# The head of a routed layer kernel: passes placed later among the blocks, loads three ahead, weight splits moved

### Which function is being tuned?

```python
x = x + 0.5 * ffn(layernorm(x))
x = x + attention(layernorm(x))     # 16 heads of 8; the scores are dim x dim products
x = x + 0.5 * ffn(layernorm(x))

def ffn(x):                         # E = 8 experts, K = 2 chosen, hidden 512
    logits = x @ gate_w + gate_b
    top_w, top_i = top_k(logits, 2)
    combine = softmax(top_w) at the two chosen experts, 0 at the others
    for e in range(8):
        out += combine[:, e] * (gelu(x @ w1[e] + b1[e]) @ w2[e] + b2[e])
    return out + gelu(x @ ws1 + bs1) @ ws2 + bs2     # a shared expert for all tokens
```

### What does the change do?

The passes of chunks 0 to 3 begin 4 half steps later, those of chunks 4 to 7 also 4 later, and those of row 2 begin 6, 5, 4 and 3 later. The first step of the walk is now n = -6 where it was -8. So `up` of block 0 stands between the passes of chunks 0 and 1. Expert splits move 4 half steps later for the first, 2 for the next four and 1 for the rest; the bias split moves 3 later. SyncE loads three blocks ahead in steps before the seventh, then catches up to five. No computation is added or left out.

```diff
--- before.py
+++ after.py
@@ -31,6 +31,8 @@
 RING = 4
 STAGED = 4
 AHEAD = 5
+HEAD_AHEAD = 3
+HEAD_STEPS = 7
 PER_GROUP = 4
 
 
@@ -44,7 +46,7 @@
          ("R", 5), ("S", 3, 0, 8))
 
 
-START = ((-12, -8, -4, 0), (10, 18, 26, 34), (48, 60, 72, 84), (112, 124, 136, 148), (187, 195, 203, 211), (219, 227, 237, 244))
+START = ((-8, -4, 0, 4), (14, 22, 30, 38), (54, 65, 76, 87), (112, 124, 136, 148), (187, 195, 203, 211), (219, 227, 237, 244))
 
 FIRST_FFN = dict(stats1=-4, norm1=0, turn1=1, split=1, low=1, gate=1, route=2, gate_tanh=2, rank=3, take_ranks=3, slots=4, weights=4,
                  count=5, table=5, share=2)
@@ -57,8 +59,8 @@
 PLANS = (FIRST_FFN, SECOND_ROUTE, MIDDLE, MIDDLE, LAST, LAST)
 
 
-EXPERT_AT = (-12, -7, -5, -3, -1, 2, 4, 6, 8)
-BIAS_AT = -10
+EXPERT_AT = (-8, -5, -3, -1, 1, 3, 5, 7, 9)
+BIAS_AT = -7
 
 
 SENDS = (("f", 0, 0), ("f", 0, 1), ("f", 0, 2), ("f", 0, 3), ("f", 1, 0), ("f", 1, 1), ("f", 1, 2), ("f", 1, 3), ("g", 2, 0),
@@ -453,15 +455,19 @@
                     if EXPERT_AT[n - STAGED] + 1 == h:
                         load_expert(n)
 
+            loaded = 0
             for n in range(FIRST_STEP, LAST_STEP):
                 parts(2 * n)
-                if 0 <= n < TOTAL and routed(n) and opens_group(n + AHEAD):
+                until = min(n + (HEAD_AHEAD if n < HEAD_STEPS else AHEAD) + 1, TOTAL)
+                early = any(opens_group(m) for m in range(loaded, until))
+                if 0 <= n < TOTAL and routed(n) and early:
                     store_block(n)
-                if 0 <= n + AHEAD < TOTAL:
-                    if opens_group(n + AHEAD) and BLOCKS[n + AHEAD][1] == 0:
+                while loaded < until:
+                    if opens_group(loaded) and BLOCKS[loaded][1] == 0:
                         sp.wait_ge(zero_ready, 16 * len(GROUPS))
-                    load_block(n + AHEAD)
-                if 0 <= n < TOTAL and routed(n) and not opens_group(n + AHEAD):
+                    load_block(loaded)
+                    loaded += 1
+                if 0 <= n < TOTAL and routed(n) and not early:
                     store_block(n)
                 parts(2 * n + 1)
```

### Where does the old version spend its time?

How to read it: one execution, slowest core, us unless ns; L and a number is a source line. 1 busy time by engine, 2 the same in 40 slices (tenths; PEclk the granted TensorE clock), 3 DMA queues, 4 the chain that set the end, 5 groups by cost and what they waited for, 6 DMA issues and landing times.

```text
span 933.8 us, 28785 instructions
## 1 busy us (share of the span) xinstructions
PE 815.9 (87%) x9547; PEld 722.7 (77%) x9578; DVE 659.1 (71%) x1902; ACT 547.8 (59%) x1256; POOL 568.0 (61%) x543
## 2 busy tenths in 40 slices
PE   2477899999549999999989999997999999999992
PEld 2355689998449898989767778897898899899771
DVE  6885976778156888787588789887866646566674
ACT  3544476785426767667644656665766666666540
POOL 3577707665772377642448774775070777777775
PEclk9967999999869999999999999998999999999996
DMA  7935435576424464634443343553443676689632
GB/s 223 285 103 126 137 75 136 141 163 153 121 60 121 100 146 109 136 93 106 117 92 89 80 123 94 117 123 88 92 113 107 152 152 150 158 188 184 151 106 82
DMA packets 232794, 118.87 MB, mean 127 GB/s; under 512 B 141586, under 2 KB 223313, under 8 KB 232657
## 3 DMA queue, kind: packets, MB, share of 16 engines
q1 hardware_dynamic: 216270, 83.44, 37.2%
q0 software_dynamic: 16384, 33.59, 14.6%
HBM read 25.99 MB, written 59.51 MB: 92 GB/s over the span
## 4 chain that ended last, share of the span: by engine, by line
PE 56%; DVE 18%; issue 8%; POOL 8%; ACT 7%; DMA 2%; SPq 1%; ACTq 0%; POOLq 0%; DVEq 0%
PE yps L678 8%; PE yps L679 7%; PE yps L680 7%; PE hps L655 7%; PE hps L656 7%; PE hps L654 7%; POOL yg L539 4%; PE c L622 3%; POOL slots_in L525 3%; PE c L589 3%; ACT xn L760 3%; DVE gl L1109 3%; ACT g L796 3%; DVE st L890 3%; PE c L582 2%
## 5 line engine op out<-in xcount | busy, mean ns | idle before, releaser
L525 POOL DMA_INDIRECT slots_in<-xhl,idx x256 | 281.7, 1100 | 229.9 <-DVE idx L970 130.9
L796 ACT ACTIVATE g<-hps,b1t 128x256 f32<-128x256 f32 (+1 forms) x832 | 350.0, 519 | 111.8 <-PE hps L656 109.6
L1109 DVE TENSOR_TENSOR gl<-g 128x1024 bf16<-128x1024 f32 x240 | 289.7, 1223 | 156.5 <-ACT g L796 154.5
L678 PE MATMUL yps<-w2h,g 128*128 (+1 forms) x1920 | 337.7, 222 | 27.1 <-DVE gl L1109 27.1
L539 POOL DMA_INDIRECT yg<-slots_out,gix x256 | 277.6, 1084 | 126.7 <-issue 76.8
L679 PE MATMUL yps<-w2l,g 128*128 (+1 forms) x1920 | 337.1, 222 | 0.0
L680 PE MATMUL yps<-w2h,gl 128*128 (+1 forms) x1920 | 337.0, 222 | 0.0
L655 PE MATMUL hps<-xT,w1h 128*128 128x256 bf16 (+1 forms) x832 | 245.6, 295 | 2.3 <-issue 0.7
L656 PE MATMUL hps<-xT,w1l 128*128 128x256 bf16 (+1 forms) x832 | 245.2, 295 | 0.0
L654 PE MATMUL hps<-xT,w1h 128*128 128x256 bf16 (+1 forms) x801 | 233.6, 292 | 4.4 <-issue 2.4
L678 PEld LDWEIGHTS yps<-w2h,g 128*128 128x128 bf16 x1920 | 191.1, 100 | 33.7 <-issue 24.5
(11 more groups left out here) (140 smaller groups left out, 666.9 us busy)
## 6 DMA issues: line engine op xcount, KB each, us to landing
slots_out<-yout SPq DMA_DIRECT2D x88, 256.0 KB
slots_in<-xhl SPq DMA_DIRECT2D x16, 512.0 KB, 3.4
slots_in<-zero SPq DMA_DIRECT2D x54, 128.0 KB
X<-in_L_attn_x_dram SPq DMA_DIRECT2D x8, 512.0 KB, 4.5
wst<-in_L_ffn_w_dram SPq DMA_DIRECT2D x16, 256.0 KB, 4.5
slots_in<-xhl,idx POOLq DMA_INDIRECT x256
yg<-slots_out,gix POOLq DMA_INDIRECT x256
out_dram<-X SPq DMA_DIRECT2D x32, 128.0 KB
```

The lines of the kernel that those rows point to most:

```text
L525: pool.indirect_dma_start(xbuf[:, :], bass.IndirectOffsetOnAxis(idx[:, f % 2, a:a + 1], 0), xhl[:, f % 2, a % TILES, :], None).then_inc(sc ...
L678: pe.matmul(bank[:, t, :], gh, at_expert(w2h, e, cols), start=False, stop=False)
L796: last = act.activation(g32[:, n % 2, j, own], hps[j][:, own], ACT.Gelu, bias=b1t[:, bass.ds(e * HC + j, 1)])
L1109: dve.tensor_tensor(gl[:, g, j:j + 2, :], g32[:, g, j:j + 2, :], top_halves(g32[:, g, j:j + 2, :]), ALU.subtract)\
```

### How long did it take before?

| | |
|---|---|
| time, median of 3 | 934.0 us |
| profiled execution: its time, its span | 935.53 us, 933.8 us |
| TensorE busy | 815.9 us (87%) |
| VectorE / ScalarE / GpSimd busy | 659.1 / 547.8 / 568.0 us |
| mean granted TensorE clock | 0.949 of full |
| chain that ended last | TensorE 56%, VectorE 18%, issue 8%, GpSimd 8%, ScalarE 7% |

### What happened to the run time?

New time over old: 1.022, so slower.

The kernel after takes 954.8 us (median of 4, 951.46 to 955.48) against 933.8 us before: ratio 1.022, 95% interval 1.0191 to 1.0249. It is 21 us slower.

The account below looks back on a forecast made before the run. TensorE was taken as held up in the head and, more, at the first combine's gather. 934.0 - 6.8 (combine) - 2.2 (head) = 925 us, range 913 to 937.

Parts of the forecast that it names:

- Two places hold TensorE up, and the second is the wait for the first gather: Head: little work between passes of chunks 0 to 3; first combine: VectorE's gather waits 26.6 us, TensorE's split waits 22.8 us.
- The combine stands one block later against the gather, minus 6.8 us on the path: First combine moves 6 half steps, second routing layer's scatters 4; one more block fits inside the wait, saving 6.8 us.
- In the head, 13.6 us gained and 11 given back, minus 2.2 us: Head: up to two blocks fill idle time, 13.6 us; chunk 1's late normalisation and scatter give back 11 us.
- Loads three ahead and later weights add no wait that I can find: SyncE's block loads and the later expert weights: no added wait, no term in the sum.
- Later combines have slack in half steps: Combines after the first still have slack to their gathers, though chunk 3's falls from about three half steps to one.
- the way named for the slower side: Head's chunk chain slips over two blocks' worth and the fourth combine waits for its gather: about 941 us; slower 0.17.

### Why was the prediction wrong?

The prediction was 925 us, faster by 9 us; the time is 954.8 us, slower by 21 us. The main cause is one that the prediction did not look at: the second, third and fourth pass of the third row of `START` (first combine, attention and second routing of chunks 0 to 3) stand 11 half steps behind the one before where they stood 12 behind it. At 11 the next chunk's first normalisation (offset 3) falls into the same half step as this chunk's second one (offset 14) and, in ScalarE's order, before this chunk's high part and turned copies (offset 15). TensorE began to turn the tiles at 328.2 us. ScalarE then waited 1.64 us for the next chunk's statistics and normalised that chunk for 3.19 us before it copied the turned tiles. TensorE waited 3.48 us for the copies and ran the gate in 3.58 us at the granted clock 0.50 (1.2 GHz) where it takes 1.85 us at 1.00. Three passes had such a wait, of 3.5, 3.9 and 3.4 us, and their gates took 3.58, 2.31 and 3.58 us. With the rest of the change kept and the passes at 54, 66, 78 and 90, 12 apart, the kernel took 929.5 us. With the third row alone changed to 54, 65, 76 and 87 on the kernel before it took 947.3 us, against 935.0 us, so the loss does not need the rest of the change. With spacing 11 kept and only that normalisation moved one half step later it took 935.6 us, and with spacing 12 and the normalisation one half step sooner it took 957.7 us. So the order on ScalarE makes the loss and removes most of it (19.2 of 25.3 us) by itself.

The Trainium skill, page "TensorE: Matmul & The Clock Gate", section "Architectural detail: the array is 16× 32×32, not 1× 128×128", says that ScalarE's and VectorE's queues are strictly first in, first out. The traces agree: the high part of the chunk began at 333.38 us, behind the other chunk's normalisation, though its input, the normalised chunk, was complete at 328.2 us. ScalarE even stood idle for 1.64 us in between, waiting for the other chunk's statistics. With that normalisation one half step later the high part began at 328.50 us. The same page, section "What's actually happening", names two levels of TensorE's clock, 1.2 and 2.4 GHz; the windows here show 0.50 right behind a stretch in which the engine was busy 1.96 of 5 us, and 1.00 at the same pass with the passes 12 apart.

Step by step:

- **Two places hold TensorE up, and the second is the wait for the first gather: right.** With the third row moved alone on the kernel before, that wait fell from 22.8 to 11.2 us; with the third row left as before and the rest changed, it rose to 34.0 us.
- **The combine stands one block later against the gather, minus 6.8 us on the path: right in direction, too large in size.** The gather was issued 8.5 us later (253.2 against 244.6 us), and TensorE's wait fell by 2.9 us, to 19.9 us. The size of a block was taken too large as well: 6.8 us is all of TensorE's busy time over 120 blocks, gates and attention included, while where only blocks run the output copies follow each other by 5.5 us (232.12, 237.64 and 243.16 us before). The 25th output copy of a routed block came 13.6 us earlier, but the combine stands three blocks later in the walk, so part of that was attention work put off and not time gained. With the passes 12 apart the whole change gained 5.5 us (929.5 against 935.0 us), where 9 were forecast.
- **In the head, 13.6 us gained and 11 given back, minus 2.2 us: right in mechanism, off in size.** The difference of the two is 2.6 us, which the sum took as 2.2. The Gelus of block 0 did push chunk 1's normalisation back. GpSimd stood idle for 11.1 us where 7 to 8 were forecast, and the first routed block still came out 4.5 us earlier (127.57 against 132.03 us). Without the third row's move, though, the head's change and the later passes of chunks 4 to 7 cost 7 us (942.0 us), because the gather then came later and the combine did not.
- **"Loads three ahead and later weights add no wait that I can find": open.** TensorE waited 8.9 us for the load of block 0 (until 34.55 us), a wait that the head of the kernel before does not have. But this is the first load that SyncE issues, at 28.0 us against 28.6 us before, so the depth of the loads does not explain it; the likely reason is that `up` of block 0 stands earlier. No run changed the loads or the weights alone, and the head came out ahead all the same.
- **"Later combines have slack in half steps": right, and the wrong thing to count.** Behind the first combine, the fourth included, none of this row waited for its gather (VectorE has no such wait from 286 to 520 us); the way named for the slower side, 941 us by that wait, did not occur. This is the step that failed: the passes were compared only with their own gathers and not with each other, and the sum has no term for their closer spacing, which costs 25.3 us (954.8 against 929.5 us). The starts 6, 5, 4 and 3 later mean spacings of 11, and the offsets 3 and 14, 8 and 19 show the collisions before any trace is read.

What stays open: with one pair of passes at spacing 11 and two at 12 the kernel took 942.3 us, 12.8 us above all at 12, while three pairs cost 25.3 us, so each is not worth the same; in the kernel with one such pair three of the four starts are odd numbers of half steps, which may cost something of its own. A second collision at spacing 11, TensorE's turn waiting for VectorE's ranks (4.7 us in all), was left in place when the normalisation was moved; it may be most of the 6.1 us between 935.6 and 929.5 us. TensorE is idle 14.6 us there from 300 to 480 us (180 - 165.4) against 7.3 us, and that wait is 4.7 us of it; this is an argument from its length and not an experiment.

### What carries over to other kernels?

In a schedule by fixed steps, a start time sets two distances: to the data that the pass waits for, and to the neighbouring pass of the same kind. Before moving a row, write the offsets of a pass and of its neighbour side by side for each in-order engine, and look for a long piece of the next pass that lands between a producer and the copy its consumer waits for. Here one half step of one instruction group was worth 19.2 us in one kernel and 28.2 us in another, more than the 5.5 us that the move was good for.

### What did the runs show that I had not expected?

A wait of about 3.5 us per pass cost more than itself: from 300 to 480 us TensorE had 23.5 us of idle time and a mean clock of 0.92, against 7.3 us and 1.00 with the passes 12 apart. The waits for xnT (10.8 us) and for the ranks (4.7 us) are 15.5 of these 16.2 us of added idle time. What they cost beside that is clock: over the whole span TensorE was busy 11.5 us longer with the same instructions (820.8 against 809.3 us), over a third of the 31.0 us between those two profiled spans. The clock did not follow every such wait alike: from 330 to 335 us the engine was busy 1.96 of 5 us, and the next 5 us ran at 0.50; from 385 to 390 us it was busy 1.81 of 5 us at 1.00, and the next 5 us ran at 0.71.
